# A graph kernel whose layer state stays scaled in SBUF, with the step to the last layer inside a hop

## The edit

The state of layers 2 and 3 is kept in `acc`, in SBUF, multiplied by four times the square root of the row's degree. In this form a hop's sums are added to it without a factor, and the norm of the state is the norm of `acc` with EPS scaled by 16 times the degree (`floor`) and a weight under the square root; `Norm.stats` has two optional arguments for that. `between` is left once, ahead of layer 2; it no longer writes the state back, and its loops are unrolled. The step from layer 2 to layer 3 is done group by group inside layer 2's third hop (`norm=True`): after a group's sums are added, it is normalised, ScalarE writes the table's rows, and VectorE adds them, times the degree, to `acc`. Dense quarter 2 moves from that hop to the first hop of layer 3, and quarter 3 to the second. The last hop scatters each group's rows, times a quarter of the root, to the output as soon as its sums are in (`to_nodes=out`), between the gathers on GpSimd.

```diff
@@ -193,6 +193,7 @@
         same_run = sb("same_run", [P, 2, T])
         first_run = sb("first_run", [P, 2, T])
         rdeg = sb("rdeg", [P, 2, T + 1])
+        deg, quarter, floor_ = (sb(n, [P, T + 1]) for n in ("deg", "quarter", "floor"))
         follows = sb("follows", [P, 2, P])
         linked = sb("linked", [P, 2, 4])
         d_meta = sb("d_meta", [P, T, RW])
@@ -264,7 +265,7 @@
                     ph.sem(f"{name}_{what}") for what in ("var", "root", "shift", "out"))
                 self.bs, self.m, self.d, self.r, self.b = take(n, 6), take(n), take(n), take(n), take(n)
 
-            def stats(self, c, rows, k):
+            def stats(self, c, rows, k, weight=None, least=None):
 
                 if not isinstance(k, int) or k:
...
@@ -278,13 +279,21 @@
                 c.do(nc.vector.tensor_tensor(self.r, bs[:, :, 2], bs[:, :, 5], ALU.add))
                 c.wait()
                 c.do(nc.vector.scalar_tensor_tensor(self.d, self.d, 0.25, self.d, ALU.mult, ALU.mult))
-                c.do(nc.vector.tensor_scalar(self.r, self.r, 1.0 / C, EPS, ALU.mult, ALU.add))
+                if least is None:
+                    c.do(nc.vector.tensor_scalar(self.r, self.r, 1.0 / C, EPS, ALU.mult, ALU.add))
+                else:
+                    c.do(nc.vector.scalar_tensor_tensor(self.r, self.r, 1.0 / C, least, ALU.mult, ALU.add))
                 c.wait()
                 c.do(nc.vector.tensor_tensor(self.r, self.r, self.d, ALU.add))
                 c.wait()
-                nc.vector.reciprocal(self.r, self.r).then_inc(self.s_var, 1)
-
-            STEPS = 7
+                if weight is None:
+                    nc.vector.reciprocal(self.r, self.r).then_inc(self.s_var, 1)
+                else:
+                    c.do(nc.vector.reciprocal(self.r, self.r))
+                    c.wait()
+                    nc.vector.tensor_tensor(self.r, weight, self.r, ALU.mult).then_inc(self.s_var, 1)
+
+            STEPS, WEIGHTED = 7, 8
 
             def root(self, act, k):
                 act.wait_ge(self.s_var, k + 1)
...
@@ -1219,8 +1228,10 @@
                     nc.vector.tensor_scalar(tb_fix, acc_fix[:], rdeg[:, 0, T:T + 1], None, ALU.mult).then_inc(s_fix, 1)
                     dve.wait_ge(s_acc, NG)
 
-        def hop(a, source, to_table=None, to_nodes=None, dense=None, base=False, places=False):
+        def hop(a, source, to_table=None, to_nodes=None, dense=None, base=False, places=False, norm=False):
...
@@ -1236,6 +1247,11 @@
             sum_fix, tb_fix = take(C), take(C)
             scan = Scan("h", a, bank[0:NB], bank[7][:, 0:C], bank[6][:, 0:C])
             place = Places(a) if places else None
+            if norm:
+                s_ydve, s_ready, s_own, s_yfix = (ph.sem("y_" + n) for n in ("dve", "ready", "own", "fix"))
+                yln, yln_fix = Norm("y", G), Norm("yf", 1)
+                y = [take(G, C) for _ in range(2)]
+                y_fix = take(1, C)
             if base:
...
@@ -1279,6 +1295,10 @@
                         sp.dma_start(vo[f][i + dense * NT], res[f]).then_inc(s_nout[f], 16)
 
                     def store(g):
+                        if norm:
+                            yln.done(sp, g)
+                            sp.dma_start(view[:, g * G:(g + 1) * G, :], y[g % 2]).then_inc(s_st[g % 2], 16)
+                            return
                         sp.wait_ge(s_tab, g + 1)
                         sp.dma_start(view[:, g * G:(g + 1) * G, :], tb[g % 2]).then_inc(s_st[g % 2], 16)
 
...
@@ -1290,15 +1310,20 @@
                             load_chunk(0, f)
                     for g in range(NG):
                         i, b = divmod(g, TURN)
-                        if to_table is not None and g:
-                            store(g - 1)
+                        if to_table is not None and g > norm:
+                            store(g - 1 - norm)
                         if base and g + 3 < NG:
                             load_base(g + 3)
                         if dense is not None and b < 2 and i:
                             store_chunk(i - 1, b)
                         if dense is not None and b >= 6 and i < NT - 1:
                             load_chunk(i + 1, b - 6)
-                    if to_table is not None:
+                    if norm:
+                        store(NG - 2)
+                        store(NG - 1)
+                        yln_fix.done(sp, 0)
+                        sp.dma_start(to_table[FIX:FIX + P, :], y_fix.rearrange("p o d -> p (o d)")).then_inc(s_fst, 16)
+                    elif to_table is not None:
                         store(NG - 1)
                         sp.wait_ge(s_fix, 2)
                         sp.dma_start(to_table[FIX:FIX + P, :], tb_fix).then_inc(s_fst, 16)
...
@@ -1334,6 +1359,15 @@
                             bln.apply(act, bcur[b % 4], bh[b % 2], ACT.Relu, g)
                             if reused(i, b, 1):
                                 store_base((b + 3) % 4, g - 1)
+                    if norm:
+                        for g in range(NG):
+                            yln.root(act, g)
+                            if g >= 2:
+                                act.wait_ge(s_st[g % 2], g // 2 * 16)
+                                act.wait_ge(s_own, g - 1)
+                            yln.apply(act, acc[:, g * G:(g + 1) * G, :], y[g % 2], ACT.Relu, g)
+                        yln_fix.root(act, 0)
+                        yln_fix.apply(act, acc_fix[:].unsqueeze(1), y_fix, ACT.Relu, 0)
...
@@ -1387,7 +1421,7 @@
 
                         b2, cols = g % 2, slice(g * G, (g + 1) * G)
                         dve.wait_ge(*scan.summed(g + 1))
-                        if to_table is not None:
+                        if to_table is not None and not norm:
                             if g >= 2:
                                 dve.wait_ge(s_st[b2], g // 2 * 16)
                             nc.vector.tensor_tensor(tb[b2], scan.rows(g), bcast(rdeg[:, a, cols], C), ALU.mult
@@ -1398,21 +1432,44 @@
                             if g >= 2:
                                 dve.wait_ge(put_out[b2].sem, g // 2 * (16 * G) + put_out[b2].at)
                             dve.wait_ge(s_acc, g + 1)
-                            nc.vector.tensor_tensor(tb[b2], acc[:, cols, :], bcast(rdeg[:, a, cols], C), ALU.mult
+                            nc.vector.tensor_tensor(tb[b2], acc[:, cols, :], bcast(share[:, cols], C), ALU.mult
                                                     ).then_inc(s_scat, 1)
+                        if norm:
+                            dve.wait_ge(s_acc, g + 1)
+                            yln.stats(Chain(dve, s_ydve, g * Norm.WEIGHTED), acc[:, cols, :], g,
+                                      rdeg[:, a, cols], floor_[:, cols])
+
+                    def own(g):
+
+                        yln.done(dve, g)
+                        for k in range(G):
+                            t = g * G + k
+                            ins = nc.vector.scalar_tensor_tensor(acc[:, t, :], y[g % 2][:, k, :], deg[:, t:t + 1],
+                                                                 acc[:, t, :], ALU.mult, ALU.add)
+                        ins.then_inc(s_own, 1)
+
+                    def fix_norm():
+
+                        c = Chain(dve, s_yfix)
+                        yln_fix.stats(c, acc_fix[:].unsqueeze(1), 0, rdeg[:, a, T:T + 1], floor_[:, T:T + 1])
+                        yln_fix.shift(dve, 0)
+                        yln_fix.done(dve, 0)
+                        c.do(nc.vector.scalar_tensor_tensor(acc_fix[:], y_fix[:, 0, :], deg[:, T:T + 1], acc_fix[:],
+                                                            ALU.mult, ALU.add))
...
@@ -1477,8 +1534,12 @@
                             stage_of_chunk(i, b % 2, b // 2)
                         if base:
                             base_stats(g)
+                        if norm and g >= 2:
+                            own(g - 2)
                         if g:
                             post(g - 1)
+                        if norm and g:
+                            yln.shift(dve, g - 1)
                         if dense is not None:
                             nln[b % 2].shift(dve, i * 4 + b // 2)
                         if base:
@@ -1486,12 +1547,19 @@
                         dve.wait_ge(got_in[g % NB].sem, got_in[g % NB].at + (g // NB + 1) * (16 * G))
                         if g >= NB:
                             dve.wait_ge(s_acc, g - (NB - 1))
-                            if to_table is not None:
+                            if to_table is not None and not norm:
                                 dve.wait_ge(s_tab, g - (NB - 1))
                         scan.group(dve, g, got[g % NB])
                     scan.keep(dve)
                     post(NG - 1)
+                    if norm:
+                        yln.shift(dve, NG - 1)
                     fix()
+                    if norm:
+                        fix_norm()
```

(148 more changed lines are left out.)

14 lines of the change are left out of this document (removed).

## The computation

```python
def _layernorm(x, axis=-1, eps=1e-05):
    m = jnp.mean(x, axis=axis, keepdims=True)
    v = jnp.var(x, axis=axis, keepdims=True)
    return (x - m) / jnp.sqrt(v + eps)

# layers 2 and 3: three hops over the edges, mean of the four states
deg = segment_sum(ones(src.shape[0]), dst, num_segments=n)
deg_inv_sqrt = where(deg > 0, rsqrt(maximum(deg, 1.0)), 0.0)
w = deg_inv_sqrt[src] * deg_inv_sqrt[dst]
x = emb
out = emb
for _ in range(3):
    x = segment_sum(w[:, None] * x[src], dst, num_segments=n)
    out = out + x
return out / 4

...
h = maximum(_layernorm(x), 0.0)
x = x + _L2_gnn_ref(h, edge_index)
h = maximum(_layernorm(x), 0.0)
x = x + _L3_gnn_ref(edge_index, h)
return x
```

## The kernel as it stood

| | |
|---|---|
| time, median of 3 runs | 9543.34 us (9521.18 to 9549.43) |
| profiled execution, its own time | 9532.63 us |
| span of the profile | 9530.9 us |
| VectorE busy | 6312.0 us (66%) |
| ScalarE busy | 2565.9 us (27%) |
| GpSimd busy | 6626.8 us (70%) |
| TensorE busy | 2006.3 us (21%) |
| gathers of the hops, L1364 | 3136, 3064.1 us, mean 977 ns |
| last scatters, L1933 | 392, 403.2 us, mean 1029 ns |

### Profiler output for the unedited kernel

One profiled execution on the slowest core, in us unless ns is written; L12 is line 12 of the kernel. 1 busy time (PEld: TensorE's weight loads), 2 busy tenths in 40 slices (PEclk: granted clock), 3 DMA queues, 4 the chain that ended last, 5 costly groups with the idle time before them and its releaser, 6 DMA issues. The chain is left out here.

```text
span 9530.9 us, 75270 instructions
## 1 busy us (share of the span) xinstructions
PE 2006.3 (21%) x10154; PEld 1160.0 (12%) x10154; DVE 6312.0 (66%) x28302; ACT 2565.9 (27%) x7508; POOL 6626.8 (70%) x6679
## 2 busy tenths in 40 slices
PE   7699786710000000004444200000000000000000
PEld 3355443410000000002222100000000000000000
DVE  9899897825764444437777669889888896443310
ACT  0011111102210122224444455555555552000000
POOL 7577777777767777777776227777771477777777
PEclk9899998965555555555555555555555555555555
DMA  7122311214422222222222233333323432211111
GB/s 156 46 59 47 61 20 23 72 51 92 110 61 53 70 73 72 73 60 72 71 71 71 70 96 91 85 85 85 69 62 119 114 89 65 53 43 27 34 42 34
DMA packets 1025183, 654.68 MB, mean 69 GB/s; under 512 B 801245, under 2 KB 902428, under 8 KB 1024680
## 3 DMA queue, kind: packets, MB, share of 16 engines
q1 hardware_dynamic: 529464, 305.53, 12.0%
q0 software_dynamic: 213312, 215.45, 10.4%
q10 hardware_dynamic: 282032, 130.27, 4.8%
HBM read 370.04 MB, written 286.49 MB: 69 GB/s over the span
## 5 line engine op out<-in xcount | busy, mean ns | idle before, releaser
L1364 POOL DMA_INDIRECT work<-table,end_idx x3136 | 3064.1, 977 | 1610.7 <-issue 861.3
L1050 DVE SCALAR_TENSOR_TENSOR bank<-bank,same_run,work 128x64 f32<-128x64 f32 x3920 | 1119.5, 286 | 1477.9 <-DMA work<-table,end_idx 1476.3
L305 ACT ACTIVATE work<-work 128x64 f32<-128x64 f32 x5491 | 1867.3, 426 | 398.5 <-DVE work L296 398.5
L1054 DVE SCALAR_TENSOR_TENSOR bank<-work,first_run,bank 128x64 f32<-128x64 f32 x3920 | 1090.9, 278 | 0.0
L1068 PE MATMUL bank<-work,follows 128*128 128x64 f32 x20 | 6.9, 448 | 5123.7 <-DVE work L1064 5123.7
L1583 POOL DMA_INDIRECT acc<-nodes,work x784 | 797.9, 1018 | 301.9 <-issue 223.5
L673 POOL DMA_INDIRECT acc<-node_tab,acc x784 | 772.5, 985 | 259.2 <-issue 259.2
L272 DVE BATCH_NORM_STATS2 work<-work 128x6 f32<-128x64 f32 x5491 | 738.6, 210 | 252.7 <-DMA work<-s_rec 140.3
L291 ACT ACTIVATE work<-work 128x14 f32<-128x14 f32 (+2 forms) x507 | 108.1, 213 | 2761.3 <-DVE work L285 2761.3
L1068 PEld LDWEIGHTS bank<-work,follows 128*128 128x128 f32 x20 | 5.0, 312 | 5125.4 <-DVE work L1064 5125.4
L764 PE MATMUL bank<-work 128*128 128x392 f16 x1552 | 516.4, 333 | 0.0
(11 more groups left out here) (204 smaller groups left out, 6957.1 us busy)
## 6 DMA issues: line engine op xcount, KB each, us to landing
table<-work SPq DMA_DIRECT2D x280, 224.0 KB, 2.0
work<-table,end_idx POOLq DMA_INDIRECT x3136, 2.4
work<-xd SPq DMA_DIRECT2D x84, 448.0 KB, 3.4
nodes<-zeros ACTq DMA_DIRECT2D x8, 3136.0 KB
work<-lowrow SPq DMA_DIRECT2D x196, 128.0 KB, 2.9
work<-in_x SPq DMA_DIRECT2D x56, 448.0 KB, 3.3
nodes<-work ACTq DMA_DIRECT2D x56, 448.0 KB, 3.6
table<-work ACTq DMA_DIRECT2D x56, 448.0 KB, 2.5
```

The lines of the kernel that those rows point to most:

```text
L305: ins = nc.scalar.activation(to[:, j, :], rows[:, j, :], func, scale=self.r[:, j:j + 1], bias=self.b[:, j:j + 1])
L1050: nc.vector.scalar_tensor_tensor(self.at(t), self.at(t - 1), same_run[:, self.a, t:t + 1], rows[:, k, :], ALU.mult, ALU.add).then_inc(self ...
L1054: nc.vector.scalar_tensor_tensor(self.first, rows[:, k, :], first_run[:, self.a, t:t + 1], self.first, ALU.mult, ALU.add).then_inc(self.s_ ...
L1364: nc.gpsimd.indirect_dma_start(got[b][:, k, :], None, source, bass.IndirectOffsetOnAxis(ap=end_idx[:, a, t:t + 1], axis=0)).then_inc(got_i ...
```

## On the chip

Faster: a run takes 2.7% less time than it did.

| | before | after |
|---|---|---|
| time, median of 4 runs | 9544.69 us (9521.18 to 9549.43) | 9284.89 us (9280.04 to 9289.40) |
| ratio | | 0.9732 (95% interval 0.9716 to 0.9749) |
| span of the profile | 9530.9 us | 9287.7 us |
| GpSimd busy | 6626.8 us (70%) | 6683.8 us (72%) |
| VectorE busy | 6312.0 us (66%) | 6317.5 us (68%) |

The kernel is 260 us faster, while the engines do as much work as before: what went is a wait of GpSimd. First the timeline of TensorE in the kernel before, the carries of the stretch ahead of those in the earlier trace rows.

The account below looks back on a forecast made before the run. GpSimd, issuing 392 indirect transfers a hop, was taken to set the pace, except in the step between layers, where it idles 256 us. Terms -255, -7, +21, -14 and +10 sum to -245: 9300 us, range 9260 to 9345.

Parts of the forecast that it names:

- step gone from the first hop of layer 3, its new tail aside: Between layers 2 and 3: the 775.5 us stretch of step and dense hop becomes one dense hop of about 521: -255.
- hop 3 of layer 2: norm for dense quarter, with its tail: Third hop of layer 2: norm replaces dense quarter, 526 to about 519 us with some 6 us added tail: -7.
- dense quarter in a hop that was plain: The dense quarter moved out of layer 2's third hop lands in a formerly plain hop: +21 us.
- last gathers and scatters in one hop: End of kernel: 497 us of gathers and 541.6 of scatters become one hop, 1025 instead of 1039: -14.
- step ahead of layer 2: Remaining step before layer 2: added multiplications fall mostly into the 77.5 us wait for ScalarE; +10 us.
- hop 2 of layer 2: Second hop of layer 2: the prediction gave it no term of its own, counted as 0.
- the hop had room: Third hop of layer 2: loses a dense quarter (VectorE busy 432.8 of 513 us); norm estimated as no more work.
- The chain feared in the forecast: Norm hop: VectorE, ScalarE and two-buffer store chain, 14 us a group instead of 9, ending at 9590; no separate chance.
- the longer chain and the columns: Step before layer 2: longer chain adds about 0.2 us to each of 28 groups, columns 3 us; within the +10.

## Looking back

### Why the prediction was right, and which terms were off

The forecast was 9300 us, 245 less than the median it started from; measured were 9284.89. In the changed part, from the last carry of layer 1 to the end of the span, the two profiles differ by 257.1 us.

**The main cause.** The kernel is faster because the step from layer 2 to layer 3 no longer keeps GpSimd waiting. GpSimd issues one indirect transfer for each 128 edges, and that sets the time of a hop (the 392 issues and the 0.3 us behind each are 489 of the 498 us of the plain hop before the last scatters); during the old step it was idle for 263.5 us, and now for 15.5. VectorE and ScalarE still do the norm, but group by group while GpSimd issues the next gathers. With the same step in a block of its own, its state in SBUF all the same, the changed part took 238.5 us longer, and GpSimd was idle for 255.5 us. With the step left out of the new hop, that hop and the next were only 11.1 us shorter (501.1 and 520.7 us for 503.9 and 529.0). So about 236 of the step's 247.5 us (the stretch with the block, 768.2, less the one with no step, 520.7) are hidden. That the state no longer passes through DRAM, with the work on VectorE that this saved, gave about 8 us, by the idle times of 263.5 and 255.5.

**Term by term**, in us:

| term | forecast | measured |
|---|---|---|
| step gone from the first hop of layer 3, its new tail aside | -255 | -255.5 |
| hop 3 of layer 2: norm for dense quarter, with its tail | -7 | -14.3 |
| dense quarter in a hop that was plain | +21 | +21.8 |
| last gathers and scatters in one hop | -14 | -17.4 |
| step ahead of layer 2 | +10 | +6.0 |
| hop 2 of layer 2 | 0 | +2.2 |
| sum | -245 | -257.1 |

(The first two: 529.0 - 776.2 - 8.3, and 503.9 - 526.5 + 8.3, with the tail of 8.3 us taken from the run without the step, 529.0 - 520.7. The sum is that of the unrounded terms.)

**The mis-sized term** is the norm hop, the hop that holds the step. The forecast kept most of what a dense hop (one with a dense quarter beside it) takes over a plain one, since VectorE would be about as busy: 519 us, some 6 us of tail among them. It took 503.9 and the tail 8.3, together 512.2. VectorE's busy share is not what lengthens a dense hop: VectorE was busy 383 of 488 us in the norm hop, and the hop ran only 2.8 us behind one without the norm. In the dense hop that it replaced, 30 of the 392 gathers took over 1.15 us instead of 0.94, each began while an operation of VectorE on 128x896 floats ran, and together they took 25.0 us more, which is about what that hop took over a plain one (526.5 us against 501). The norm hop has no such operation and no such gather: GpSimd's mean is 951 ns there, 1005 in a dense hop. With two additions of 128x896 a group put into the last hop, where VectorE was busy 309 of 950 us even so, that hop took 47.1 us more, by longer issues alone. The Trainium skill (SBUF — State Buffer, Who interferes with whom) says that a VectorE instruction with two SBUF inputs contends with a GpSimd instruction that reads SBUF; the longer issues, 1.80 us beside such an addition against 0.94, agree, if an issue's read of its indices from SBUF is what waits, which no run here separates.

**That the hop had room** for the step in place of the dense quarter was right, but it has none for both. VectorE was busy 383 of 488 us in it. With the dense quarter put back beside the norm it was busy 612 of 650 us, GpSimd waited for buffers that VectorE had not yet added up, and the hop took 682.9 us. So moving the quarter on is part of the gain: with it left there the kernel took 9436 us. The chain feared in the forecast, 14 us a group in the norm hop, did not come; 503.9 us over 56 groups are 9.0.

**The last hop** was right in kind: gathers and scatters do not overlap, since GpSimd issues both. With the scatters in a block of their own again the end took 1033.6 us, against 1022.3 merged and 1039.7 before. So of the 17.4 us, 11.3 come from merging. The scatter block without the load of the state took 9.3 us less than before (532.3 for 541.6), with one wide VectorE operation for 14 scatters where there were two (issues of 1018 ns for 1029 on average, some 4 us), and GpSimd waited 9.5 us for the first scatter where it had waited 13.2. Some 3 us go the other way: the plain hop ahead now follows a dense hop, and takes 501.2 for 498.1.

**The step ahead of layer 2** with the hop behind it grew by 6.0 us, not 10. The step itself, up to the first gather, grew by 7.4 (263.3 for 255.9), and the hop's gathers took some 2 us less. The added work of VectorE fell mostly into its wait for ScalarE, which went from 77.5 to 35.4 us. That the 7.4 us are the longer chain and the columns, as forecast, was not tried. The 2.2 us of the next hop, which the forecast put at nothing, are in its gathers (mean 1002 ns for 996); why these are longer was not tried.

### What to carry to other kernels

Look for the stretches in which the engine that sets the pace does nothing: a step that had kept GpSimd idle for 256 us cost 11 us once it ran, group by group, beside that engine's own work. First add up what the other engines already do in the hop that is to take it: with the dense quarter left in place the same move made the changed part 98 us shorter (4140.4 to 4042.2) instead of 257. Merging two stages that one engine issues saved little: 11 us of 1034, most of it the turn between them.

### What the runs showed of the hardware

An indirect DMA issue on GpSimd (0.94 us) took up to 2.9 us when it began while VectorE ran additions or multiplications of f32 on 128x896 with both operands in SBUF; the 2.9 us, in the first hop of layer 3 before, were beside two such operations in a row. 112 additions of 128x896 made a hop 47 us longer though VectorE had the time; the same additions in 14 pieces each made it 77 us longer. In both runs the issues that began within additions ended 0.81 to 0.83 us after the last of the row, so what counts is how long the back-to-back operations run, not the size of one. Yet seven `scalar_tensor_tensor` of 128x64 in a row with a factor for each partition (1.45 us, both tensors in SBUF) lengthened no gather of the norm hop beyond 1.07 us: 17 gathers that began with over 0.4 us of such a row still to run took 0.94 to 0.96 us, so they did not wait for its end. Why these are harmless was not tried.
